# Order of the Gram product on TensorE and of the copy of turned on ScalarE, in a convolution kernel with a software pipeline

### What is the reference?

```python
# stage 1, with x (b, c, h*w) after the group norm
xn = xf / max(norm(xf over channels), EPS)
sim = relu(einsum('bcq,bck->bqk', xn, xn)) ** 2
t = conv_w @ xf + conv_b
x = x + einsum('bqk,bck->bcq', sim, t)
# stage 2, a deformable 3x3 convolution of the group norm of x
offset, mask, ad = three 3x3 convolutions of gn(x)
p = grid + steps + offset + 2 * (1 - sigmoid(ad)) * steps
x_off = bilinear sample of gn(x) at p, four corners      # 9 taps per pixel
x = x + conv(x_off * sigmoid(mask) * ad_m, w_conv)
```

### Which lines change?

On TensorE the Gram product of a unit is made in the slot before, behind that slot's transposes and ahead of its conv; the mix of the unit before stands at the head of the slot. On ScalarE the copy of the previous group's turned stands ahead of the slot's relu and square.

```diff
@@ ScalarE, body
                     if "C" in stages:
                         first_product(i, par, g)
-                    slot(i, par, g, stages)
                     if g >= 1 and "C" in stages:
                         copy_group(i, g - 1)
                     if g < 1 and "D" in stages:
                         copy_group(i - 1, NG - 1)
+                    slot(i, par, g, stages)
@@ TensorE
-            def similarity(n, par, slot):
-                if unit_at(slot) is not None:
-                    gram(n, par, unit_at(slot))
+            def mix_last(n, slot):
                 if unit_at(slot - 1) is not None:
                     mix(n, unit_at(slot - 1))
+
+            def gram_next(i, par, g, stages):
+                if "B" in stages and unit_at(NG + g + 1) is not None:
+                    gram(i + 1, 1 - par, unit_at(NG + g + 1))
+                if "A" in stages and unit_at(g + 1) is not None:
+                    gram(i + 2, par, unit_at(g + 1))
@@ TensorE, slot
                 n, m = i + 2, i + 1
+                if "B" in stages:
+                    mix_last(m, NG + g)
+                if "A" in stages:
+                    mix_last(n, g)
...
-                    similarity(m, 1 - par, NG + g)
...
-                    similarity(n, par, g)
@@ TensorE, body
                     slot(i, par, g, stages)
                     if "C" in stages:
                         turn(i, g)
+                    gram_next(i, par, g, stages)
                     if g >= 1 and "C" in stages:
                         convolve(i, g - 1)
```

### What did one profiled run look like?

The page is one execution under the profiler, slowest core; times in us unless marked ns, Lnnn a source line. Parts: engine busy times, 40 slices in busy tenths (PEclk is TensorE's granted clock), DMA queues, the critical chain, the costliest instruction groups (busy, mean ns, idle before and its releaser), DMA issues.

```text
span 3230.3 us, 52411 instructions
## 1 busy us (share of the span) xinstructions
PE 2470.3 (76%) x10240; PEld 1238.2 (38%) x10240; DVE 2250.9 (70%) x8933; ACT 1855.0 (57%) x4482; POOL 2189.2 (68%) x2311
## 2 busy tenths in 40 slices
PE   7877777777777777777778777778777777777765
PEld 3433334333433334433334433334334344333322
DVE  2477667776677777767676677766777677777776
ACT  4565555565555656656555565655556566566643
POOL 0656677666677676776666777666766767767776
PEclk9899999999999999989999999998999999999966
DMA  1767776777777777777777777777777777777776
GB/s 48 214 203 238 236 237 211 237 223 234 233 229 230 233 234 231 241 223 226 231 230 233 238 214 237 225 233 229 226 229 232 235 232 242 221 229 234 234 248 185
DMA packets 366825, 725.05 MB, mean 224 GB/s; under 512 B 41933, under 2 KB 206694, under 8 KB 366566
## 3 DMA queue, kind: packets, MB, share of 16 engines
q0 software_dynamic: 184320, 604.13, 61.1%
q1 hardware_dynamic: 182246, 118.67, 11.9%
HBM read 621.83 MB, written 100.81 MB: 224 GB/s over the span
## 4 chain that ended last, share of the span: by engine, by line
PE 45%; ACT 21%; issue 15%; DVE 15%; DMA 1%; ACTq 1%; POOL 1%; DVEq 1%; POOLq 0%
PE gramian L700 13%; PE conv L671 13%; PE turned L663 9%; ACT sample L320 7%; ACT relu L325 7%; DVE partial L643 6%; ACT partial L312 5%; PE side L729 4%; DVE summed L643 3%; PE acc L710 2%; ACT tT L348 2%; DMA patch<-patches,idx 1%; POOL patch L293 1%; PE small L721 1%; DVE a_stats L591 1%
## 5 line engine op out<-in xcount | busy, mean ns | idle before, releaser
L293 POOL DMA_INDIRECT patch<-patches,idx x2304 | 2188.5, 950 | 1026.2 <-issue 587.5
L643 DVE SCALAR_TENSOR_TENSOR partial<-patch,weight,partial 128x128 f32<-128x128 f32 x4608 | 1345.4, 348 | 835.4 <-ACT partial L312 829.0
L663 PE MATMUL turned<-ident,summed 128*128 128x128 f32 x2304 | 485.4, 316 | 708.4 <-ACT sample L320 421.7
L312 ACT ACTIVATE partial<-patch,weight 128x128 f32<-128x128 f32 x2304 | 711.3, 362 | 111.4 <-DMA patch<-patches,idx 79.5
L663 PEld LDWEIGHTS turned<-ident,summed 128*128 128x128 f32 x2304 | 301.2, 144 | 1211.0 <-DVE summed L643 684.3
L325 ACT ACTIVATE relu<-gramian 128x512 f32<-128x512 f32 x512 | 305.4, 597 | 770.9 <-PE gramian L700 770.8
L643 DVE SCALAR_TENSOR_TENSOR summed<-patch,weight,partial 128x128 f32<-128x128 f32 x2304 | 679.4, 339 | 0.1
L671 PE MATMUL conv<-sample,wconv 128*128 128x512 f32 x1152 | 677.9, 674 | 0.0
L700 PE MATMUL gramian<-xg 128*128 128x512 f32 x1024 | 608.6, 679 | 4.0 <-ACT tT L348 2.6
L710 PE MATMUL acc<-sim,tT 128*128 128x512 f32 x1024 | 541.9, 611 | 23.1 <-DVE scaled L487 22.6
L320 ACT ACTIVATE sample<-turned 128x512 f32<-128x512 f32 x576 | 335.5, 582 | 9.7 <-PE turned L663 9.6
(11 more groups left out here) (80 smaller groups left out, 1434.7 us busy)
## 6 DMA issues: line engine op xcount, KB each, us to landing
patches<-xT SPq DMA_DIRECT2D x128, 640.0 KB
patch<-patches,idx POOLq DMA_INDIRECT x2304, 3.7
x_in<-x_dram SPq DMA_DIRECT2D x32, 512.0 KB, 5.1
out_dram<-result SPq DMA_DIRECT2D x64, 256.0 KB, 3.7
wconv<-w_conv_dram SPq DMA_DIRECT2D x1, 576.0 KB, 4.0
wpred<-w_pred_dram SPq DMA_DIRECT2D x1, 135.0 KB, 2.8
grid<-grid_dram SPq DMA_DIRECT2D x1, 72.0 KB, 2.5
shift<-shift_dram SPq DMA_DIRECT2D x1, 72.0 KB, 2.1
```

Of the source, the lines that this page charges most:

```text
L293: nc.gpsimd.indirect_dma_start(patch[:, g % RING, j, :], None, tables[par], bass.IndirectOffsetOnAxis(ap=idx[:, par, col:col + 1], axis=0) ...
L312: last = nc.scalar.activation(partial[:, g % 2, j, :], patch[:, g % RING, j, 0:P], ACT.Copy, scale=weight[:, par, 0, col:col + 1])
L643: nc.vector.scalar_tensor_tensor(out=summed[:, g % SUMS, j, :] if c == 3 else partial[:, g % 2, j, :], in0=patch[:, g % RING, j, c * P:(c ...
L663: last = nc.tensor.transpose(turned[:, j * P:(j + 1) * P], summed[:, g % SUMS, j, :], ident[:])
```

### What were the times without the change?

| | |
|---|---|
| median of 3 runs | 3220.12 us (3213.41 to 3229.81) |
| profiled execution | 3232.11 us, span 3230.3 us |
| PE busy | 2470.3 us (76%) |
| DVE busy | 2250.9 us (70%) |
| POOL busy | 2189.2 us (68%) |
| ACT busy | 1855.0 us (57%) |
| DMA, mean rate | 224 GB/s |
| idle of DVE before partial, ended by ACT partial | 829.0 us |
| idle of ACT before relu, ended by PE gramian | 770.8 us |
| idle of PE before turned, ended by ACT sample | 421.7 us |
| mean granted TensorE clock | 0.924 |

### What did the forecast say?

A TensorE-ScalarE ring and GpSimd's gathers set the pace; after the change the gathers limit, at 90 us an image. Stalls of 7.7 less 1.7 us kept give 3220 - 32 x 6.0 = 3028 us, range 2982 to 3110 us.

### Faster or slower?

New time over old: 0.9614, so faster.

The changed kernel takes 3099.51 us (median of 4 runs, 3089.89 to 3103.99), the kernel before 3224.97 us (median of 4, 3213.41 to 3230.8). The ratio is 0.9614 (95% interval 0.9587 to 0.9641): 125 us faster.

The account below looks back on a forecast made before the run.

Parts of the forecast that it names:

- The ring between TensorE and ScalarE: Relu, square, copy, transposes, conv, side work, Gram product, next relu: 6.20 us in a nine-tap predictor slot, 4.51 us without taps.
- the time in which the gathers stand still: GpSimd's stalls, some 248 us or 7.7 us an image, laid to long slots delaying the next image's indices.
- Takes the sample copy (0.59 us) and conv (0.91 us) out of the ring: From last transposes to relu and square: first product 1.5 us earlier per two slots, 0.75 us a slot.
- still waits for mix: ScalarE's xT copy waits for mix and pixel transposes; 1.7 us an image kept for this and the first images.
- So the gathers become the limit: 90 us an image: On GpSimd, one gather every 1.25 us, 5.0 us a slot, was to set the pace after the change.
- the allowance above 90 us: 1.7 us an image kept above the gathers' pace, for predictor slots, the xT copy's wait and the first images.
- the 13 of the sum: Gain of the slots: 0.75 us a slot over 18 slots, 13 us an image, more than the stalls of 7.7.
- the whole forecast: A gain of 6.0 us an image over 32 images, from 3220 to 3028 us.
- The 5.7 us that the prediction gave for TensorE's work in a slot with taps: TensorE's work in predictor slots, some 5.7 us, was to keep those slots above 5 us.
- The way to the slower side: Later relu, TensorE idle before mix, falling clock: 0.1 us more a slot, 3278 us; slower by over 0.5%: chance 0.04.

### Why was the prediction partly right?

**Main cause.** The gain comes from ScalarE's part alone. With the copy of turned ahead of relu and square, and TensorE's order as before, the kernel took 3010.6 us against 3215.4, 205 us less: TensorE's transposes no longer wait for a copy that stands behind the slot's relu and square (that wait was 421.7 us before and is gone). TensorE's part works against it: on top of the other it costs 89 us (3099.5 us), or 85 us when each kernel is compared with the kernel before on its own chip, and alone it made the kernel 218 us slower (3433.0 us). The measured 125 us are what is left.

**The ring between TensorE and ScalarE: right.** The prediction said that the slots were held by a ring of relu, square, copy, transposes, conv, side work (pixel transposes, taps, rows of the inverse) and Gram product, and that a gain would show in the time in which the gathers stand still (248 us before). These stalls fell to 117 us with the change, by 131 us, and to 29 us with the copy moved alone.

**"Takes the sample copy (0.59 us) and conv (0.91 us) out of the ring": this step failed, in conv.** The copy's part was right and undersized. Counted as the prediction counts, half of 0.59 us in each of 18 slots is 5.3 us an image; moved alone, the copy took an image from 97.8 to 90.5 us, 7.3 us, down to about the 90.0 us of the gathers. What it would give without that floor was not measured. The step counted a piece taken out of the way, while the move opens the ring that closed in every slot.

Conv's part brought no gain, and TensorE's part as a whole had the wrong sign. Moving the Gram product ahead of conv takes conv out of the way to relu only where ScalarE has nothing else to do between its copy and its relu. In slots with pixel transposes, taps or rows of the inverse, ScalarE has a side step ahead of the relu that waits for TensorE's side work, and that work, behind conv already, now stood behind the Gram product and the mix too. ScalarE's wait at the copy of the pixel transposes (xT) went to 175.4 us (95.6 before, 6.5 with the copy moved alone). VectorE's wait for the group sums went to 104.1 us (21.2 before, 2.5 with the copy moved alone).

**What in TensorE's order costs: mostly the place of the mix.** The prediction said that the copy to xT "still waits for mix", but allowed 1.7 us an image for that and for the first images together, and didn't see that the diff moved the mix from behind the side work to its front. With the mix put back, and the Gram product still ahead of conv, the kernel took 3024.0 us: 75 of the 89 us came back (66 of the 85 by the ratios). With the mix left in front, and relu and square moved ahead of ScalarE's side steps instead, it took 3063.3 us: 36 us (27 by the ratios). Whether the Gram product ahead of conv costs anything by itself is not shown: 3024.0 and 3010.6 us come from different chips, and their ratios to the kernel before, 0.9371 to 0.945 and 0.9312 to 0.9385, overlap. VectorE's wait for conv at the residual was longer, 73.2 us against 22.8. Nor could a gain of conv's 0.91 us have shown beside the copy moved alone, which left only 29 us of stalls.

**"So the gathers become the limit: 90 us an image": wrong for this kernel.** It took 93.6 us an image. With three gathers a slot in place of four it took 93.5, so they weren't its limit. That step does hold for the copy moved alone: 90.5 us. The size of the forecast, 192 us for a measured 125 (3028 us for 3099.5), is off by this: the allowance above 90 us should have been 3.6 us an image, not 1.7, and the slots gained 4.2 us an image, not the 13 of the sum. The time lies within the range of 2982 to 3110 us, near its upper end, and this is in part luck: the copy moved alone brought more than the whole forecast (7.3 against 6.0 us an image), and TensorE's part, which was to add to it, took 3.1 us back. The 5.7 us that the prediction gave for TensorE's work in a slot with taps is too high as well: in such a slot of the kernel before, TensorE's work from the transposes to the mix ran from 1540.51 to 1545.82 us, 5.3 us.

**The way to the slower side**, relu behind the copy, idle time of TensorE before the mix and a falling clock, did not decide the outcome. TensorE's wait for the square before the mix took 15.1 us in the whole run, against 10.1 before. The granted clock did fall, from 0.924 to 0.903 in the profiled runs. With the copy moved alone it was 0.918 to 0.926, against 0.926 to 0.933 for the kernel before beside it, and with the mix put back it was 0.922 to 0.926. Whether the lower clock is part of the 89 us or only follows from TensorE's idle times is open. It is not needed for the gain of relu and square moved ahead of the side steps, which came at 0.901 to 0.903.

**The transfer of the table** was a plausible other cause of the stalls left, since the first gather of an image came 3 to 6 us after its indices. Written in three parts ahead of time it landed early enough, and the time stayed at 3096.0 us. The instruction or transfer that the profile names at the end of a wait is not the cause of the time when the next limit is as close behind it.

### What carries over to other kernels?

Ask of each instruction that is moved ahead what is now behind it: on an in-order engine an early result is worth nothing if its consumer stands behind a step that waits for the work just pushed back. Break a ring between two engines at the link that has slack (here relu and square, whose results are needed a slot later, and which can stand behind the copy), then look whether a second move is still needed; try the two parts of such a change apart before they are kept together. Work that other engines wait for in their stream (here group sums and transposes) goes ahead of work that only feeds a later slot, such as the mix.

### What did the runs show of the hardware?

After an idle of TensorE the same two matmuls took 1.91 us, and 1.04 us seven us earlier; the timeline of the changed kernel:

```profile
1516.53 1.04 PE L700 MATMUL gramian<-xg 128*128 128x512 f32 x2
...
1522.74 1.25 PE L663 MATMUL turned<-ident,summed 128*128 128x128 f32 x4 [3.45 <-DVE summed L643]
...
1523.78 1.91 PE L700 MATMUL gramian<-xg 128*128 128x512 f32 x2
...
1525.48 1.92 PE L671 MATMUL conv<-sample,wconv 128*128 128x512 f32 x2
...
1527.53 0.69 DVE L481 TENSOR_TENSOR result<-conv,x 128x512 f32<-128x512 f32 x1 [3.03 <-PE conv L671]
```

The stretch from 1522 to 1529 us, and the matching one of the kernel with the copy moved alone (the last three figures are granted clock, DMA share and GB/s):

```profile
1522.00:1529.00 7.00, 6.26 (x12) 3.03 (x12) 3.71 (x13) 2.96 (x7) 5.45 (x6) 0.53 0.72 205
```

```profile
1476.00:1483.00 7.00, 6.76 (x18) 3.40 (x19) 5.08 (x20) 2.38 (x6) 5.17 (x7) 0.76 0.73 222
```

The granted clock of 0.53 is close to the lower level (1.2 of 2.4 GHz). The idle before it was 3.45 us; VectorE then waited 3.03 us for conv, which the change had put behind the Gram product. With the copy moved alone the matching idle was 3.53 us, the granted clock 0.76 and VectorE's wait 1.07 us; there too the two matmuls of the Gram product took 1.97 us, but behind the conv. Why the clock differed after idles of about the same length was not tested. So a Gram product that is put ahead of awaited work delays it by about twice its usual time where it falls into such a stretch.

The Trainium skill, page "TensorE: Matmul & The Clock Gate", section "Terms", says that a monitor watches how busy TensorE is and gates its clock, with half rate and full rate as states; the stretch behind the idle, with its granted clock of 0.53, agrees.
